# Second convolution in thirds over pairs of strips, and a new order of TensorE's blocks, in a fused window-attention and convolution block

## The chip, the cores and the metric

The kernel runs on one core of a Trainium2 chip. A core has TensorE (PE: matmuls and transposes; its weight loads are shown apart as PEld), VectorE (DVE), ScalarE (ACT), GpSimd (POOL) and SyncE (SP), which issues the DMAs here. Each engine works through its own list of instructions in order and waits on semaphores. The metric is device time in microseconds; before is the median of 3 runs, 1985.03 us (1984.31 to 1985.12).

## The reference

The input is 8 images of 96 channels and 96 x 96 pixels. Attention runs in windows of 8 x 8 pixels with 4 heads of 16; then come a gated 1x1 convolution ("conv1") and a 3x3 convolution ("conv2") with edge padding.

```python
xw = windows(x)                                  # [1152, 64, 96]
xn = (xw - mu) / jnp.sqrt(var + EPS) * ln_w
q, k, v = jnp.split(xn @ qkv_w.T + qkv_b, 3, axis=-1)
scores = jnp.einsum('bhnd,bhmd->bhnm', q, k) / jnp.sqrt(QD) + bias
o = jnp.einsum('bhnm,bhmd->bhnd', softmax(scores), v) @ proj_w.T + proj_b
x = x + image(o)
a, b = jnp.split(conv1x1(x, cw1) + cb1, 2, axis=1)
y = a * jax.nn.sigmoid(b)
y = conv3x3(edge_pad(y), cw2) + cb2
return x + jnp.where(y >= 0, y, 0.1 * y)
```

## The kernel before

An image is cut into 12 strips of 8 rows (`ROWS`), 96 strips in all (`NSTRIP`). A strip has 768 pixels (`TOK`), that is 12 windows or 6 blocks of two windows; halves of it have 384 (`HALF`). All five engines run the same Python loop, `iterations`, unrolled over the strips: iteration g makes one block of every step, each for the strip that the table `BEHIND` names (conv2 works 10 strips behind the load of x). So one iteration is one strip's worth of every step, software-pipelined, and the order of blocks inside an iteration is written out by hand in each engine's `body`. Waits (`after`) name the step and strip whose end is needed; many are left out because a later wait in the same list implies them.

The steps of one strip, on PE unless said: `transpose_in` (L896, six transposes of x to pixels by channels, "T1"); statistics and normalising (DVE, POOL, ACT; L585 is DVE's negated mean, six columns); `transpose_back` (L910, three transposes for each half); `q_and_k_high` and `q_and_k_low` (L922, twelve matmuls of 384 columns that use 64 of the array's columns each); `v_rows` (L953 to L955); `scores` (a bias matmul pair, L986, and 12 small matmuls of 32 rows and 64 columns in `tiles`, L965), whose row maximum DVE reduces (L637); `scores_transposed` (bias pair L1002, and 36 small matmuls, L965); `less_maximum` (L1017, subtracts the maximum, with POOL's diagonal matrix L827); the exponential (ACT L465); `sums` (L1029, 32 columns of the array) and `times_v` (L1043, 32 columns); reciprocal, product and the split of the result in a high and a low part (DVE L647, L656, L665, L673); `project_high` and `project_low` (L1059 to L1070); the residual (DVE L689); a high and a low part of it (ACT L474, POOL L837); `conv1_b` and `conv1_a` (L1077 to L1079, three matmuls for each half); gate (ACT L485) and product (DVE L705), sides (L717), high and low part of y (ACT L509, POOL L850).

Conv2 (L1131) takes a padded strip of 10 rows and 98 columns. SP copies halo rows from the neighbouring strips (`fill_halos`, L329 and L331) and stacks channels of y's low part under the high part (`stack`, L347 to L352: `y_a`, `y_b`, `y_c`), so that 21 matmuls (9 + 9 + 3, with 96-column weights in fp32r) give one half of a strip: 384 columns, 4 rows. Two halves are 42 matmuls, issued in six pieces of seven that stand between other blocks. Each half has a PSUM bank of its own (`BK_CONV2 = (6, 2)`). ACT takes 0.9 Relu of it (L500), DVE adds a tenth of it to the residual (`slope`, L729), POOL adds the Relu part (L863), SP stores the strip (L371) and loads a new x (L362) into one of four slots.

PSUM has eight banks; each block writes the ones named by its `BK_` constant, and the waits ahead of a block are mostly for the bank to have been read.

Of the kernel before, what the change touches and what calls it, by code (L numbers as in the profile page):

```python
# [5 lines left out]
F32 = mybir.dt.float32  # L6
F32R = mybir.dt.float32r
# [53 lines left out]
def build(nc, d, out):  # L61
    ctx = ExitStack()
    with ctx:
# [47 lines left out]
        with ExitStack() as first:  # L111
# [40 lines left out]
        x2 = [sb(f"x2_{i}", [C, TOK], F32) for i in range(SLOTS)]  # L152
        x2_h = sb("x2_h", [C + 1, TOK], F32R)
        y_a = sb("y_a", [128, SLOTS, ROWS + 2, PADW], F32R)
        y_c = sb("y_c", [C + 1, PAIR, ROWS + 2, PADW], F32R)
# [11 lines left out]
        BEHIND = dict(  # L167
            ldx=0, T1=4, bn=2, aggr=2, var=2, rstd=2, shift=2, norm0=4, T2_0=5, xnh0=5, xnl0=3, norm1=5,
            T2_1=5, xnh1=5, xnl1=3, QKh=5, QKl=5, V=5, qh=5, kh=5, ql=3, kl=3, khead=3, qheadh=6, qheadl=3,
            vh=5, S0=6, max0=4, diag0=3, STa0=6, STd0=6, exp0=6, S1=6, max1=4, diag1=3, STa1=6, STd1=6,  # L170
            exp1=6, SUM=6, PV=6, recip=4, on=4, oh=5, ol=5, projh=7, projl=7, x2=5, x2h=7, x2l=5, C1b_0=7,
            C1a_0=7, gate0=7, y0=5, C1b_1=7, C1a_1=8, gate1=8, y1=5, side=5, ya=8, ylow=5, halh=4, hall=4,
            stk=5, cv0=10, cv1=10, cv2=10, cv3=10, cv4=10, cv5=10, relu0=10, leaky0=8, add0=8, relu1=10,
            leaky1=8, add1=8, st=7)
        LONGEST = 10
# [34 lines left out]
        y_a_full = [sem(f"y_a_full{i}") for i in range(SLOTS)]  # L210
        stacked = [sem(f"stacked{i}") for i in range(SLOTS)]
        STACKS = 2 + 3
        B_LOADS, I_LOADS, W_LOADS = 3, 2, 8
        conv2_done = [sem("conv2_done0"), sem("conv2_done1")]
        positive_done = [sem("positive_done0"), sem("positive_done1")]
        slope_done = [sem("slope_done0"), sem("slope_done1")]
        add_done = [sem("add_done0"), sem("add_done1")]
# [3 lines left out]
        def iterations(eng, body):  # L221
            for g in range(NSTRIP + LONGEST + 1):
                body(g // SLOTS, g % SLOTS)

        def strip(turn, phase, behind):
            return turn * SLOTS + (phase - behind)

        def there(s):
            return not isinstance(s, int) or 0 <= s < NSTRIP

        def slot(phase, behind):
            return (phase - behind) % SLOTS

        def uses(turn, phase, behind):

            return turn + (phase - behind) // SLOTS + 1

        def after(eng, semaphore, s):

            if isinstance(s, int):  # L240
                if s < 0:
                    return
                s = min(s, NSTRIP - 1)
            eng.wait_ge(semaphore, s + 1)

        def not_first(step, name, turn, phase):

            s = strip(turn, phase, BEHIND[name])
            if not isinstance(s, int) or s != 0:
                step(turn, phase)  # L250
# [15 lines left out]

        def blocks(ap):
            return ap.rearrange("p (b n) -> p b n", n=N)
# [3 lines left out]
        def _(sp):  # L272
            def x_strip(s):
                return strip_of(d["x"], s)

            def strip_of(t, s):
                v = t.rearrange("b c (r i) w -> b r c (i w)", i=ROWS)
                b, r = s // STRIPS_PER_IMAGE, s % STRIPS_PER_IMAGE
                if isinstance(s, int):
                    return v[b, r]  # L280
                return v[bass.ds(b, 1), bass.ds(r, 1)].rearrange("b r c n -> (b r c) n")
# [28 lines left out]
            def fill_halos(turn, phase, behind, y_tile, slots, split, done):  # L310

                q = strip(turn, phase, behind)
                if not (there(q) or q == NSTRIP):
                    return
                at = q % STRIPS_PER_IMAGE
                here, before = slot(phase, behind) % slots, slot(phase, behind + 1) % slots
                rows = y_tile[0:C, :, :, :].rearrange("p s i w -> p (s i) w").bitcast(F32)
                R = ROWS + 2
                own_first, own_last = R * here + 1, R * before + ROWS
                if isinstance(q, int):  # L320
                    top, bottom = (own_first, own_last) if at == 0 else (own_last, own_first)
                    top, bottom = slice(top, top + 1), slice(bottom, bottom + 1)
                else:
                    inside = (at + (STRIPS_PER_IMAGE - 1)) // STRIPS_PER_IMAGE
                    top = bass.ds(inside * (own_last - own_first) + own_first, 1)
                    bottom = bass.ds(inside * (own_first - own_last) + own_last, 1)
                if there(q):
                    sp.wait_ge(split, q + 1)
                    sp.dma_start(rows[:, R * here:R * here + 1, :], rows[:, top, :]).then_inc(done, 16)  # L329
                if not isinstance(q, int) or q > 0:  # L330
                    sp.dma_start(rows[:, R * before + R - 1:R * before + R, :], rows[:, bottom, :]).then_inc(done, 16)  # L331

            def halos_of_y_a(turn, phase):
                fill_halos(turn, phase, BEHIND["halh"], y_a, SLOTS, y_h_done, halo_h_done)

            def halos_of_y_low(turn, phase):
                fill_halos(turn, phase, BEHIND["hall"], y_low, PAIR, y_l_done, halo_l_done)

            def stack(turn, phase):

                s = strip(turn, phase, BEHIND["stk"])
                if not there(s):
                    return
                i, k = slot(phase, BEHIND["stk"]), slot(phase, BEHIND["stk"]) % PAIR
                halos = 16 * 2 * NSTRIP if isinstance(s, int) and s == NSTRIP - 1 else 16 * (2 * s + 3)
# [871 lines left out]
```

## Time and profile before

| | before |
|---|---|
| median of 3 runs | 1985.03 us |
| profiled execution: time, span | 1980.54 us, 1978.8 us |
| mean granted clock of TensorE | 0.994 |
| PE busy | 1937.6 us, 98% |
| PEld busy | 1430.2 us, 72% |
| DVE busy | 1498.1 us, 76% |
| POOL busy | 1131.9 us, 57% |
| ACT busy | 1051.9 us, 53% |

The span runs from the first to the last instruction; the execution's own time adds 1.7 us. Matmuls overlap in the pipeline, so the duration of one (some 340 ns) is no measure of its cost: the distance from one matmul to the next is, and the chain in order of time shows it, since it cuts the time at the point where each piece hands over to the next. A group like "L1131 x7" there is seven conv2 matmuls in a row. [...]

### The profile page before, as it was taken

The numbers are of one execution on the slowest core, as the hardware profiler recorded it, in microseconds if no ns is written. First come the engines' busy times: TensorE is split into PE (matmuls) and PEld (weight loads), VectorE is DVE, ScalarE is ACT, GpSimd is POOL, SyncE is SP. The second block draws the span as 40 slices with busy tenths as digits, with TensorE's granted clock in tenths as the row PEclk, the third lists the DMA queues.
The fourth block names the chain that finished last, engine by engine and source line by source line (L and its number), as shares of the span: only waits on it lengthen the run. The fifth ranks groups of instructions, "written<-read, shape, count | busy, mean of one in ns | idle before, by whom it ended". The sixth has DMA issues, their size and how long they took to land.

```text
span 1978.8 us, 59930 instructions
## 1 busy us (share of the span) xinstructions
PE 1937.6 (98%) x25558; PEld 1430.2 (72%) x25558; DVE 1498.1 (76%) x3195; ACT 1051.9 (53%) x2123; POOL 1131.9 (57%) x868
## 2 busy tenths in 40 slices
PE   5899999999999999999999999999999999999997
PEld 2577777777777777777777777777777777777776
DVE  5877777777777777777777777777777777777772
ACT  4555555555555555555555555555555555555541
POOL 2556565655565656565655656565556565656562
PEclk8999999999999999999999999999999999999999
DMA  2133333333333333333333333333333333323333
GB/s 91 39 85 92 85 93 86 94 86 94 86 95 85 95 81 97 82 89 90 92 88 84 95 83 93 86 93 86 94 86 94 86 94 83 97 80 92 87 83 106
DMA packets 100239, 174.54 MB, mean 88 GB/s; under 512 B 56227, under 2 KB 56678, under 8 KB 99846
## 3 DMA queue, kind: packets, MB, share of 16 engines
q1 hardware_dynamic: 99974, 170.71, 32.1%
q8 instruction: 202, 3.31, 0.7%
q14 instruction: 63, 0.52, 0.1%
HBM read 31.54 MB, written 28.31 MB: 30 GB/s over the span
## 4 chain that ended last, share of the span: by engine, by line
PE 96%; DVE 1%; DMA 1%; SPq 1%; ACT 1%; issue 0%; POOLq 0%; POOL 0%; DVEq 0%; ACTq 0%
PE psum L1131 38%; PE psum L965 9%; PE psum L922 6%; PE psum L1017 4%; PE psum L1077 4%; PE psum L1002 4%; PE psum L1043 4%; PE psum L910 4%; PE psum L1029 4%; PE psum L1079 3%; PE psum L1078 3%; PE psum L986 3%; PE psum L896 2%; PE psum L1059 2%; PE psum L1060 2%; PE psum L1070 2%
## 5 line engine op out<-in xcount | busy, mean ns | idle before, releaser
L827 POOL TENSOR_TENSOR max_diag<-row_max,consts 128x768 bf16<-128x768 f32 x192 | 290.0, 1531 | 363.0 <-DVE row_max L637 363.0
L1131 PE MATMUL psum<-y_a,w_a 128*96 128x384 f32 x1728 | 389.2, 352 | 5.0 <-DMA y_c<-y_low 3.7
L1131 PE MATMUL psum<-y_b,w_b 128*96 128x384 f32 x1728 | 361.2, 344 | 0.0
L1131 PEld LDWEIGHTS psum<-y_a,w_a 128*96 128x96 f32 x1728 | 259.1, 163 | 90.5 <-issue 63.4
L837 POOL TENSOR_TENSOR x_l<-x,x_h 96x768 fp32r<-96x768 f32 x96 | 173.6, 1808 | 248.2 <-ACT x_h L474 248.2
L1131 PEld LDWEIGHTS psum<-y_b,w_b 128*96 128x96 f32 x1728 | 275.2, 162 | 24.4
L863 POOL TENSOR_TENSOR x<-x,positive 96x384 f32<-96x384 f32 x192 | 193.1, 1006 | 167.8 <-DVE x L729 167.8
L647 DVE RECIPROCAL r_sum<-psum 128x384 f32<-128x384 f32 x96 | 245.5, 2557 | 41.1 <-PE psum L1029 41.1
L637 DVE TENSOR_REDUCE row_max<-psum 128x12 f32<-128x768 f32 x192 | 183.7, 957 | 109.3 <-PE psum L965 98.3
L465 ACT ACTIVATE e_sb<-psum 128x768 f32<-128x768 f32 x192 | 155.8, 811 | 206.4 <-PE psum L1017 206.4
L500 ACT ACTIVATE positive<-psum 96x384 f32<-96x384 f32 x192 | 93.4, 487 | 279.3 <-PE psum L1131 279.3
L405 ACT ACTIVATE xn_t<-psum,shift,rstd 128x96 f32<-128x96 f32 x576 | 204.1, 424 | 2.5
L850 POOL TENSOR_TENSOR y_low<-y,y_a 96x784 f32<-96x784 f32 x96 | 180.4, 1879 | 4.4 <-ACT y_a L509 4.4
L689 DVE SCALAR_TENSOR_TENSOR x<-psum,w,x_in 96x384 f32<-96x384 f32 x192 | 109.3, 609 | 93.4 <-PE psum L1070 93.3
L705 DVE SCALAR_TENSOR_TENSOR y<-gate,psum 96x384 f32<-96x384 f32 x192 | 105.6, 550 | 96.2 <-PE psum L1079 55.1
L418 ACT ACTIVATE xn_h<-psum 96x384 f16<-96x384 f32 x192 | 93.3, 486 | 140.2 <-PE psum L910 140.2
L812 POOL TENSOR_TENSOR q_head_l<-q_l,consts 128x768 f16<-128x768 f16 x96 | 158.6, 1652 | 2.4 <-DVE q_l L606 2.3
L796 POOL TENSOR_TENSOR rstd<-var_eps,neg_half 128x6 f32<-128x6 f32 x96 | 127.6, 1329 | 50.1 <-DVE var_eps L586 50.1
L474 ACT ACTIVATE x_h<-x 96x768 fp32r<-96x768 f32 x96 | 80.9, 843 | 127.7 <-DVE x L689 127.7
L729 DVE SCALAR_TENSOR_TENSOR x<-psum,x 96x384 f32<-96x384 f32 x192 | 105.2, 548 | 55.2 <-ACT positive L500 55.2
L1077 PE MATMUL psum<-x_h,w_h 97*96 97x384 f32 x384 | 137.9, 359 | 3.1 <-DVE r_sum L647 3.1
L1131 PE MATMUL psum<-y_c,w_c 97*96 97x384 f32 (+1 forms) x576 | 133.8, 340 | 0.0
(107 smaller groups left out, 4248.1 us busy)
## 6 DMA issues: line engine op xcount, KB each, us to landing
y_b<-y_a SPq DMA_DIRECT2D x96, 367.5 KB, 3.4
x_in<-in_x SPq DMA_DIRECT2D x96, 288.0 KB, 3.2
out<-x SPq DMA_DIRECT2D x96, 288.0 KB, 2.6
y_a<-y_low SPq DMA_DIRECT2D x96, 122.5 KB, 2.7
y_b<-y_low SPq DMA_DIRECT2D x96, 122.5 KB, 2.6
y_c<-y_low SPq DMA_DIRECT2D x96, 122.5 KB, 2.5
y_c<-y_low SPq DMA_DIRECT2D x96, 122.4 KB, 2.4
y_c<-y_low SPq DMA_DIRECT2D x96, 122.2 KB, 2.3
```

The lines of the kernel that those rows point to most:

```text
L405: last = nc.scalar.activation(xn_t[:, b, :], bank(BK_T1[k], slice(0, 128), slice(C * (b % HB), C * (b % HB) + C)), ACT.Identity, bias=shif ...
L465: nc.scalar.activation(e_sb[:, j, :, :], bank_pair(BK_ST[j], slice(0, HALF)), ACT.Exp, scale=1.0 / SS).then_inc(exp_done[j], 1)
L637: nc.vector.tensor_reduce(row_max[:, 12 * j:12 * j + 12].rearrange("p (k a) -> p k a", k=2), bank_pair(BK_S[j], slice(0, HALF)).rearrange( ...
L647: nc.vector.reciprocal(r_sum[:, :], bank(BK_SUM, slice(0, 128), slice(0, HALF))).then_inc(r_sum_done, 1)
L812: nc.gpsimd.tensor_tensor(q_head_l[:, :, :].rearrange("p b (h n) -> p b h n", h=2), q_l[:, :, :].unsqueeze(2).broadcast_to([128, NB, 2, N] ...
L827: nc.gpsimd.tensor_tensor(max_diag[:, r, :], row_max[:, r].unsqueeze(2).broadcast_to([128, 12, N]), samepos[:, :].unsqueeze(1).broadcast_t ...
L837: nc.gpsimd.tensor_tensor(x2_l[:, :], x2[slot(phase, BEHIND["x2l"])][:, :], x2_h[0:C, :].bitcast(F32), ALU.subtract).then_inc(x2_l_done, 1)
L850: nc.gpsimd.tensor_tensor(y_low[:, i % PAIR, 1:ROWS + 1, :], y[:, :, :], y_a[0:C, i, 1:ROWS + 1, :].bitcast(F32), ALU.subtract).then_inc(y ...
L863: nc.gpsimd.tensor_tensor(x2_s[:, cols], x2_s[:, cols], positive[:, cols], ALU.add).then_inc(add_done[j], 1)
L965: mm = nc.tensor.matmul(bank(first_bank + pair, slice(64 * w, 64 * w + 64), slice(2 * N * n, 2 * N * n + 2 * N)), stationary[r:r + 32, b, ...
L1077: nc.tensor.matmul(o, w1_h[:, wc], x2_h[:, cols], start=True, stop=False)
L1131: mm = nc.tensor.matmul(bank(BK_CONV2[j], slice(0, C), slice(0, HALF)), weights, rhs, start=(m == 0), stop=(m == 2 * TAPS + 2))
```

## The change

An iteration now covers two strips (a pair, `NPAIR = 48`), and every `body` is rewritten for the pair with both strips' blocks in an order of their own; `BEHIND` is gone and strips are named directly (`2 * g - 5`). The tiles of y hold 18 rows (a pair of strips with its halo), three of them for `y_a` instead of four, two for the others as before; `x2` has eight slots in one tensor. Halo copies and stacking are done once per pair, the store writes two strips at once, and x is loaded behind the store.

Conv2 goes over the pair's 16 rows in three thirds of 32 columns: 21 matmuls of 512 columns for each, nine pieces of seven per pair. All three thirds use PSUM bank 5. Relu, slope and add work on thirds of 512. The bias matmuls that opened `scores` and `scores_transposed` are blocks of their own (`scores_bias`, `transposed_bias`), and PE's list puts blocks of one kind side by side. All PSUM banks are assigned anew and the waits rewritten to fit. In the diff, the body is SP's, and the wait on `y_l_done` is in `gated`, half 1.

```diff
+PROWS = 2 * ROWS + 2
+THIRDS, THIRD = 3, W // 3
+NPAIR = NSTRIP // PAIR
+X2_SLOTS = 8
+Y_SLOTS = 3
...
-        y_a = sb("y_a", [128, SLOTS, ROWS + 2, PADW], F32R)
+        y_a = sb("y_a", [128, Y_SLOTS, PROWS, PADW], F32R)
...
-        BK_T1, BK_T2 = (7, 5), (5, 4)
-        BK_Q, BK_K, BK_V = 4, 6, 3
-        BK_S, BK_ST = (0, 2), (0, 0)
-        BK_SUM, BK_PV = 1, 4
-        BK_PROJ = (3, 2)
-        BK_C1_B, BK_C1_A = (6, 1), (0, 7)
-        BK_CONV2 = (6, 2)
+        BK_T1, BK_T2 = (6, 4), (4, 2)
+        BK_Q, BK_K, BK_V = 2, 3, 7
+        BK_S, BK_ST = (2, 0), (6, 0)
+        BK_SUM, BK_PV = 1, 7
+        BK_PROJ = (6, 7)
+        BK_C1_B, BK_C1_A = (3, 0), (3, 2)
+        BK_CONV2 = (5, 5, 5)
...
+            def body(g):
+                halos_of_y_a(g - 3)
+                halos_of_y_low(g - 3)
+                stack(g - 4)
+                store(g - 5)
+                load_x(2 * g + 1)
+                load_x(2 * g)
...
-                nc.scalar.activation(positive[:, HALF * j:HALF * j + HALF], bank(BK_CONV2[j], slice(0, C), slice(0, HALF)),
-                                     ACT.Relu, scale=0.9).then_inc(positive_done[j], 1)
+                nc.scalar.activation(positive[:, q], bank(BK_CONV2[q], slice(0, C), slice(0, 512)).rearrange("p (i w) -> p i w", w=THIRD),
+                                     ACT.Relu, scale=0.9).then_inc(positive_done[q], 1)
...
+                nc.vector.scalar_tensor_tensor(x2_third(p, q), bank(BK_CONV2[q], slice(0, C), slice(0, 512)).rearrange("p (i w) -> p i w", w=THIRD),
+                                               0.1, x2_third(p, q), ALU.mult, ALU.add).then_inc(slope_done[q], 1)
...
+                    after(dve, y_l_done, s - 1)
...
-                        yield w2[:, tap, :], y_tile[:, k, ROWS // 2 * j + tap // 3:ROWS // 2 * (j + 1) + tap // 3, tap % 3:tap % 3 + W]
+                        yield w2[:, tap, :], y_tile[:, k, tap // 3:tap // 3 + PAIR * ROWS, THIRD * q + tap % 3:THIRD * q + tap % 3 + THIRD]
...
+                if piece == 0:
+                    after(pe, slope_done[2], p - 1, NPAIR)
+                    pe.wait_ge(y_a_full[i], 16 * at)
+                if piece == 3:
+                    after(pe, slope_done[0], p, NPAIR)
+                if piece == 6:
+                    after(pe, slope_done[1], p, NPAIR)
...
+                    mm = nc.tensor.matmul(bank(BK_CONV2[q], slice(0, C), slice(0, 512)), weights, rhs,
+                                          start=(m == 0), stop=(m == 2 * TAPS + 2))
```

DVE's new list, shortened to a line per group, with strips counted from 2g (so -5 is the odd strip whose attention ends first): slope 1 (of pair g-6); variance -4; maximum -5, 0; reciprocal -6; product -6; gated -7, 1; `o_high` -6; gated -7, 0; maximum -5, 1; slope 2 (g-6); `o_low` -6; `xn_low` -4; sides -7; residual -6; `k_low`, `q_low`, `k_by_head` -4; statistics, aggregate, variance -3; maximum -4, 0; reciprocal, product, `o_high`, `o_low` -5; slope 0 (g-5); gated -6, 1; residual -5; maximum -4, 1; gated -6, 0; `xn_low` -3, 0; sides -6; `xn_low` -3, 1; `q_low`, `k_low`, `k_by_head` -3; statistics, aggregate -2.

PE's list, before (one strip) and after (one pair):

```python
# before
conv1_a(1); conv2(0); scores(1); transpose_back(0); scores(0); conv2(1); transpose_back(1); conv2(2)
scores_transposed(1); less_maximum(1); project_high; project_low; transpose_in; q_and_k_high
scores_transposed(0); q_and_k_low; less_maximum(0); v_rows; conv2(3); sums; conv2(4); conv2(5)
conv1_a(0); conv1_b(0); times_v; conv1_b(1)
# after: strips counted from 2g, conv2 of pair g-5
scores_transposed(-5, 1); project_high(-6); project_low(-6); q_and_k_high(-4); q_and_k_low(-4)
conv2(0); transpose_in(-3); v_rows(-4); scores_bias(-4, 0); less_maximum(-5, 1); scores(-4, 0)
conv2(1); sums(-5); times_v(-5); conv1_b(-6, 0); conv1_b(-6, 1); conv2(2)
conv1_a(-6, 1); conv1_a(-6, 0); project_high(-5); project_low(-5); scores_bias(-4, 1); scores(-4, 1)
transpose_back(-3, 0); transpose_back(-3, 1); conv2(3); transposed_bias(-4, 0); transposed_bias(-4, 1)
scores_transposed(-4, 1); scores_transposed(-4, 0); less_maximum(-4, 0); q_and_k_high(-3); q_and_k_low(-3)
less_maximum(-4, 1); v_rows(-3); transpose_in(-2); conv2(4); conv2(5); conv1_b(-5, 0); conv1_b(-5, 1)
sums(-4); times_v(-4); scores_bias(-3, 0); scores(-3, 0); conv2(6); conv2(7); conv1_a(-5, 1); conv2(8)
conv1_a(-5, 0); scores_bias(-3, 1); transposed_bias(-3, 0); scores(-3, 1); scores_transposed(-3, 0)
less_maximum(-3, 0); transpose_back(-2, 1); transpose_back(-2, 0); transposed_bias(-3, 1)
```

## Rows read from the trace of the kernel before

**Rows 1.** The page: busy time of the engines, and the chain that ended last by engine.

```profile
PE 1937.6 (98%) x25558; PEld 1430.2 (72%) x25558; DVE 1498.1 (76%) x3195; ACT 1051.9 (53%) x2123; POOL 1131.9 (57%) x868
...
PE 96%; DVE 1%; DMA 1%; SPq 1%; ACT 1%; issue 0%; POOLq 0%; POOL 0%; DVEq 0%; ACTq 0%
```

**Rows 2.** The chain in order of time, one strip: start us, length us, what.

```profile
1000.05 1.41 PE psum L1131 x7
1001.46 0.33 PE psum L910 x3
1001.79 1.25 PE psum L1131 x7
1003.03 0.34 PE psum L1002 x2
1003.38 0.62 PE psum L965 x36
1004.00 0.43 PE psum L1017 x2
...
1005.99 0.77 PE psum L922 x8
...
1009.25 1.30 PE psum L1131 x7
...
1011.34 2.67 PE psum L1131 x14
...
1015.87 0.35 PE psum L1077
...
1018.66 0.29 PE psum L965 x12
1018.95 0.46 PE psum L910 x3
...
1020.03 1.41 PE psum L1131 x7
```

**Rows 3.** Busy by stretch: us, engines PE to POOL, granted clock, DMA share, GB/s.

```profile
1957.00:1960.00 3.00, 3.00 (x11) 2.57 (x11) 0.00 (x0) 0.00 (x0) 0.00 (x0) 0.50 0.41 110
...
46.15:61.13 14.98, 11.79 (x212) 7.02 (x213) 13.04 (x28) 8.07 (x18) 6.66 (x6) 0.89 0.01 2
...
1000.05:1020.03 19.98, 19.98 (x267) 14.82 (x267) 15.49 (x33) 10.88 (x23) 11.78 (x9) 1.00 0.34 89
```

**Rows 4.** Groups by line, 1961.2 to 1963.2, full clock: weight loads of conv2.

```profile
L1131 PEld LDWEIGHTS psum<-y_a,w_a 128*96 128x96 f32 x8 | 1.3, 162 | 0.1
```

**Rows 5.** Groups by line, 1957.65 to 1959.30, half clock: the same loads.

```profile
L1131 PEld LDWEIGHTS psum<-y_a,w_a 128*96 128x96 f32 x6 | 1.7, 276 | 0.3
```

**Rows 6.** Weight loads in order of time, the same stretch.

```profile
1957.42 1.88 PEld L1131 LDWEIGHTS psum<-y_a,w_a 128*96 128x96 f32 x6
```

**Rows 7.** Groups by line, whole run, DVE: busy us, mean ns, idle before.

```profile
L647 DVE RECIPROCAL r_sum<-psum 128x384 f32<-128x384 f32 x96 | 245.5, 2557 | 41.1 <-PE psum L1029 41.1
...
L673 DVE TENSOR_TENSOR o_l<-o_n,o_h 128x384 fp32r<-128x384 f32 x96 | 129.9, 1353 | 0.1
...
L585 DVE TENSOR_SCALAR neg_mean<-mean_var 128x6 f32<-128x6 f32 x96 | 113.3, 1180 | 3.3
...
L729 DVE SCALAR_TENSOR_TENSOR x<-psum,x 96x384 f32<-96x384 f32 x192 | 105.2, 548 | 55.2 <-ACT positive L500 55.2
```

**Rows 8.** DMA issues: KB each, median us from issue to landing.

```profile
x_in<-in_x SPq DMA_DIRECT2D x96, 288.0 KB, 3.2
...
y_c<-y_low SPq DMA_DIRECT2D x96, 122.5 KB, 2.5
```

**Rows 9.** SP's queue in order of time, one strip.

```profile
1000.46 0.94 SPq L362 DMA_DIRECT2D x_in<-in_x  x1
1004.95 0.51 SPq L329 DMA_DIRECT2D y_low<-y_low  x1
...
1008.64 2.91 SPq L352 DMA_DIRECT2D y_c<-y_low  x3
```

More of the change, by code:

```diff
@@ L209, in build, with there, after @@
         halo_h_done, halo_l_done = sem("halo_h_done"), sem("halo_l_done")
-        y_a_full = [sem(f"y_a_full{i}") for i in range(SLOTS)]
-        stacked = [sem(f"stacked{i}") for i in range(SLOTS)]
+        y_a_full = [sem(f"y_a_full{i}") for i in range(Y_SLOTS)]
+        stacked = [sem(f"stacked{i}") for i in range(Y_SLOTS)]
         STACKS = 2 + 3
         B_LOADS, I_LOADS, W_LOADS = 3, 2, 8
[L214 to L217, printed above, removed]
+        conv2_done = [sem(f"conv2_done{i}") for i in range(THIRDS)]
+        positive_done = [sem(f"positive_done{i}") for i in range(THIRDS)]
+        slope_done = [sem(f"slope_done{i}") for i in range(THIRDS)]
+        add_done = [sem(f"add_done{i}") for i in range(THIRDS)]
         block = ctx.enter_context(nc.Block())
         def iterations(eng, body):
[L222 to L250, printed above, removed]
+            for g in range(NPAIR + LONGEST + 1):
+                body(g)
+        def there(s, count=NSTRIP):
+            return 0 <= s < count
+        def after(eng, semaphore, s, count=NSTRIP):
+            if s >= 0:
+                eng.wait_ge(semaphore, min(s, count - 1) + 1)
         def bank(b, rows, cols):
@@ L314, in fill_halos @@
+            def fill_halos(p, y_tile, slots, split, done):
+                if not (there(p, NPAIR) or p == NPAIR):
                     return
[L315 to L322, printed above, removed]
-                else:
-                    inside = (at + (STRIPS_PER_IMAGE - 1)) // STRIPS_PER_IMAGE
-                    top = bass.ds(inside * (own_last - own_first) + own_first, 1)
-                    bottom = bass.ds(inside * (own_first - own_last) + own_last, 1)
@@ L327, in fill_halos @@
[L327 to L337, printed above, removed]
@@ L339, in stack @@
-            def stack(turn, phase):
-                s = strip(turn, phase, BEHIND["stk"])
-                if not there(s):
+                here, before = p % slots, (p - 1) % slots
+                edge = p % PAIRS_PER_IMAGE == 0
+                rows = y_tile[0:C, :, :, :].bitcast(F32)
+                if p < NPAIR:
+                    sp.wait_ge(split, 2 * p + 1)
+                    src = rows[:, here, 1] if edge else rows[:, before, PROWS - 2]
+                    sp.dma_start(rows[:, here, 0], src).then_inc(done, 16)
+                else:
+                    sp.wait_ge(split, NSTRIP)
@@ L343, in stack, with halos_of_y_a, halos_of_y_low @@
+                if p > 0:
+                    src = rows[:, before, PROWS - 2] if edge else rows[:, here, 1]
+                    sp.dma_start(rows[:, before, PROWS - 1], src).then_inc(done, 16)
+            def halos_of_y_a(p):
+                fill_halos(p, y_a, Y_SLOTS, y_h_done, halo_h_done)
+            def halos_of_y_low(p):
+                fill_halos(p, y_low, PAIR, y_l_done, halo_l_done)
+            def stack(p):
+                if not there(p, NPAIR):
                     return
-                i, k = slot(phase, BEHIND["stk"]), slot(phase, BEHIND["stk"]) % PAIR
@@ L969, in tiles, with scores_bias @@
                 return mm
[L971 to L973 removed]
+            def scores_bias(s, j):
                 if not there(s):
@@ L1101, in conv1_a, with products @@
+            def conv1_a(s, j):
+                if not there(s):
+                    return
+                if j == 0:
+                    after(pe, gate_done[0], s)
+                if j == 1:
+                    if s % PAIR == 1:
+                        after(pe, max_done[0], s + 2)
                 conv1(j, 0, BK_C1_A[j]).then_inc(conv1_done[j], 1)
-            def products(j, i):
-                for w2, y_tile, k in ((w2_a, y_a, i), (w2_b, y_b, i % PAIR)):
+            def products(q, p):
+                for w2, y_tile, k in ((w2_a, y_a, p % Y_SLOTS), (w2_b, y_b, p % PAIR)):
@@ L1112, in conv2 @@
-            def conv2(turn, phase, piece):
-                s = strip(turn, phase, BEHIND[f"cv{piece}"])
-                if not there(s):
+                    yield w2_c[0:r, row, :], y_c[0:r, p % PAIR, row:row + PAIR * ROWS, THIRD * q:THIRD * q + THIRD]
+            def conv2(p, piece):
+                if not there(p, NPAIR):
                     return
-                i, at = slot(phase, BEHIND[f"cv{piece}"]), uses(turn, phase, BEHIND[f"cv{piece}"])
-                j = piece // 3
+                i, at, q = p % Y_SLOTS, p // Y_SLOTS + 1, piece // 3
```

664 lines of the change are left out of this document (360 added, 304 removed).

## The prediction

> **What bounds the kernel now.** I read the page's first part and its chain first, then the chain in order of time for one strip from the middle of the run, then a stretch at half clock, then the other engines. TensorE (PE) is busy 98% of the span and 96% of the chain that ended last is PE [rows 1]. In the chain by time the same block (seven matmuls of conv2 behind `scores`, whose matmuls use 32 rows and 64 columns of the array, "tiles" below) comes at 1000.05 and again at 1020.03: one strip takes 20.0 us, and everything in it is PE, row after row [rows 2]. So it is PE's own sequence that sets the pace: 96 x 20.0 = 1920 of the 1978.8 us span; the other 58.8 are start, filling and draining. DVE is next with 15.5 us of each 20.0 [rows 3].
>
> Two kinds of loss are to be seen inside PE's sequence. **First, the pace of conv2.** [...] At full clock a weight load of conv2 takes 162 ns [rows 4]; it can start only when the matmul before it has started, so 162 plus a hand-over of 16 makes 178. Late in the run, behind a wait for a DMA, the granted clock is 0.50 (1.2 GHz) [rows 3]. There the loads take 276 ns each [rows 5] and six of them, each starting with a matmul, span 1.88 us [rows 6]: (1.88 - 0.276) / 5 = 321 ns from one to the next, and 384 columns at 1.2 GHz are 320. At half clock the matmul sets the pace and nothing is added to its columns; at full clock the load does. **Second, the price of changing the array's shape.** Compare equal blocks in [rows 2] by what ran ahead of them. Conv2's seven: 1.25 against 1.41 behind 32-row tiles (0.17 more) and 1.30 behind `v_rows` (0.06); fourteen behind `sums`: 2.67 against 14 x 0.178 (0.18). Three transposes: 0.33 behind conv2, 0.46 behind tiles (0.13). `less_maximum`: 0.43 behind tiles, against 0.34 for the same shape behind conv2 (0.10). The first conv1 matmul behind `times_v`: 0.35 (0.18). Tiles themselves: 36 take 0.62 and 12 take 0.29, so 0.0137 each and 0.125 to enter. Q and K: eight take 0.77, four pairs of 384 columns at 0.162, so 0.12 to enter. Changes between full-array kinds (conv2, conv1, projection, transposes, biases) cost about nothing.
>
> **The change, part by part. (1) Conv2 in thirds.** A pair of strips has 2 x 42 = 84 matmuls of 384 columns now and 63 of 512 then; the columns are the same 32,256. Before: 84 x 0.178 = 14.95 us. [...] 63 x 0.216 = 13.61: **1.34 us less per pair**. No row has 512 columns of this type. Bounds: if the 18 ns beside the 160 belong to every matmul, 231 ns, 14.55, gain 0.40; if they grow with the columns, 237 ns, gain 0. I take 216, because at half clock there is no extra at all [rows 5, 6]. [...]
>
> **(2) Order of blocks.** Per pair before: 8 entries into tiles (1.00), their exits 2 x (0.17 + 0.13 + 0.10 + 0.12) = 1.04, Q/K entries and two exits each 2 x 0.32 = 0.64, `v_rows` 0.12, `sums` and `times_v` apart, entry 0.13 (as tiles) and exit 0.18 each, 2 x 0.62 = 1.24: 4.04. After: the bias matmuls stand apart from the tiles, and tiles come in 6 groups (0.75) with exits to projection, conv2, conv2 (0.17 each), transposes (0.13) and twice `less_maximum` (0.10): 0.84; Q and K in one block per strip: entries 0.24, exits 0.17 and 0.10, 0.51; `v_rows` 0.06; `sums` and `times_v` joined: 2 x 0.18 in, 0.18 and 0.10 out, 0.64. Sum 2.80: **1.24 less per pair**. Four of these neighbours (K/Q to conv2, `sums` to `times_v`, `v_rows` to a bias, `times_v` to a bias) are in no row; with each from 0 to 0.18 the gain is 1.0 to 1.5. Pair: 40.0 - 1.34 - 1.24 = **37.4 us**.
>
> **(3) Waits that the new order brings.** I laid the blocks of the new order end to end with these durations (T1 of the odd strip ends at 5.1 us, its predecessor's `sums` at 9.1, the first third of conv2 at 12.5, T1 of the even strip begins at 21.8, conv2 ends at 33.7) and looked at what stands behind each PE wait. The first of these sums: tiles 0.62, projection 6 x 0.178 + 0.17, Q and K 6 x 0.162 + 0.12, conv2 1.51 + 0.17, T1 (`transpose_in`, six transposes) 0.5: 5.1; then `v_rows` 0.56, bias 0.34, `less_maximum` 0.34, tiles 0.29, conv2 1.68, `sums` 0.8: 9.1. All three thirds share PSUM bank 5, so a third waits until ACT's Relu and DVE's slope have read the one before. Their own time, 0.55 for the slope [rows 7] and no more for the Relu, scaled by columns to 0.73 each, 1.5 us, lies under conv1, projection, a bias, tiles and transposes: 3.5 us (1.06 + 1.06 + 0.33 + 0.29 + 0.79). But slope of third 0 is queued on DVE behind reciprocal, product, `o_high` and `o_low` of the odd strip: 2.56, 0.55 (taken as the slope's), at most 1.35, 1.35 [rows 7], then 0.73: 5.6 to 6.5 us from the end of `sums`; PE has 6.7 until it wants the second third. `project_low` of that strip wants `o_low` after 5.2 us, DVE gives it after 4.9 to 5.8. So 0 to 0.6 us of waiting per pair; I take 0, since GpSimd has nothing to run there until that slope, and `o_low` is long only beside GpSimd (rival D). Behind a waiting `project_low` stand PE's whole queue and, for DVE, the residual.
> x: `load_x` of an even strip is issued on SP behind the one of the odd strip, which waits for `residual` at about 16.5; with 3.2 to landing [rows 8] and up to 0.94 for each of the two issues [rows 9] it is there at 20.7 to 21.6, PE wants it at 21.8. Stack DMAs: from the first halo of `y_low` to the landing of the last `y_c` piece it is 1008.64 + 2.91 + 2.5 - 1004.95 = 9.1 us [rows 8, 9]; a pair's transfers have 1.8 times a strip's bytes. In the layout `y_low` of the neighbouring pair is ready at 25.8 and conv2 wants the stack 14.2 us later. I take 11.1 (issues as now, landing 1.8 times); the end where all scales is 16.4, which would cost 2.2 us per pair. The store, two strips at once, has eight slots of `x2` and hides. Halos halve. ACT, DVE and POOL lose a little: three 512-column steps for four of 384; DVE stays at about 30.8 of 37.4 us.
>
> **(4) Start and end.** Without conv2, strips run at DVE's pace: 15.0 us with DVE at 13.0 and PE at 11.8 [rows 3]. The new pipeline has six such strips instead of about four: 3 us each, 6. At the end two pairs of conv2 stand alone, with five waits of about 1.5 on bank 5, 8 us. So 14 us more (bounds 5 and 30).
>
> **Sum.** 48 x 2.58 = 124, less 14: 110 us. The profiled execution took 1980.5, so 1870.5; the median of the runs, 1985.0, is 4.5 above that execution, so **1875 us**.
>
> **Rivals. A, forecast:** as above, 1850 to 1895 with the bounds of order, ends and the 0 to 0.6 us. **B, the 512-column matmul keeps the overhead:** 231 to 237 ns, 0.94 to 1.34 us per pair more, 45 to 64: 1920 to 1939. For it: load and columns are nearly equal at full clock, so [rows 2] alone cannot tell them apart; against it: [rows 5, 6]. [...] **C, new waits:** DVE, the stack or x is late by 0.5 to 2 us per pair, 24 to 96 us: 1899 to 1971. For it: spares of 0.2 to 1 us by my layout; against: DVE has 6 us of slack per pair. **D, slower:** DVE becomes the bound in the run between T1 and the second third. A DVE step on six columns, `neg_mean`, takes 1.18 us, and `o_low` 1.35 against the slope's 0.55 for as many columns [rows 7]: steps that read and write SBUF alone stand still while GpSimd finishes an instruction, 0.8 to 1.1 us each time. If the new order puts more of them beside GpSimd, bank 5 and `project_low` pass the delay to PE, and the kernel is slower from 2.3 us per pair onward (110 / 48), that is from 3.3 us of added DVE time with the 1 us of spare. Three more such waits per strip, 1 us each, are 6 us per pair, 5 on the path: 240 less 110, 2115. Against: the two longest already wait now, and GpSimd's load doesn't grow.
>
> **How the numbers follow.** A 0.60, B 0.14, C 0.16, D 0.07, about no change 0.03 (C and D's edge). The range reaches over A and B and the nearer half of C: 1845 to 1945; it leaves out D, the rest of C, and a little below. Faster by over 0.2%, about what a measurement of this kernel can tell from no change, 0.90; within it 0.03; slower 0.07.
>
> **What would show it.** In the chain by time, seven conv2 matmuls of 512 columns entered from equal work take 1.51 us (B: 1.62 to 1.66); the same block returns after 37.4 us; entry prices stay 0.1 to 0.18 and there are fewer of them; idle ahead of conv2, of `project_low` and of T1 stays under 0.6 us per pair (C: the wait table names DVE's slope, a y_c or an x_in DMA there). D would show as PE busy under 90% with DVE's slope or `o_low` as releaser. I am wrong if PE's sequence sums to something else than 37.4, or if idle time enters it.

## The result, and the profile after

The changed kernel takes 1965.14 us (median of 4 runs, 1964.88 to 1967.6), the kernel before 1984.88 us in the same comparison: a ratio of 0.9904, with a 95% interval of 0.9887 to 0.9921. It is faster, by some 20 us; 110 were forecast (1875 us, range 1845 to 1945). The direction came true, the size did not, and the range missed.

| | before | after |
|---|---|---|
| profiled span | 1978.8 us | 1963.2 us |
| pair of strips, steady state | 39.96 us | 39.10 us (forecast 37.4) |
| span less 48 pairs | 60.7 us | 86.4 us |
| conv2 per pair | 84 x 0.178 = 14.95 us | 63 x 0.2435 = 15.34 us (forecast 13.61) |

The page of the kernel after: busy time, and the chain that ended last by engine (answers to [rows 1]).

```profile
PE 1902.6 (97%) x24550; PEld 1297.9 (66%) x24550; DVE 1470.7 (75%) x3147; ACT 998.6 (51%) x2075; POOL 1116.8 (57%) x820
...
PE 93%; DVE 2%; POOL 1%; SPq 1%; DMA 1%; ACT 1%; issue 1%; POOLq 0%; ACTq 0%; DVEq 0%
```

PE is still what bounds the kernel. Its sequence over one pair stands in the chain in order of time of the kernel after (start us, length us, what; L1169 is conv2, L1096 the projection, L978 the tiles, L934 Q and K, L1113 conv1), which answers to [rows 2]:

```profile
1002.45 0.18 PE psum L1096
...
1004.96 1.71 PE psum L1169 x7
...
1008.90 1.10 PE psum L934 x12
...
1011.51 3.42 PE psum L1169 x14
...
1017.88 0.29 PE psum L978 x12
1018.17 3.57 PE psum L1169 x14
...
1022.27 1.71 PE psum L1169 x7
...
1028.00 0.34 PE psum L1096
...
1030.33 1.90 PE psum L1169 x7
...
1034.22 1.88 PE psum L1169 x7
...
1037.55 0.35 PE psum L1113
...
1038.78 1.70 PE psum L1169 x7
...
1041.55 0.18 PE psum L1096
```

The same projection block comes at 1002.45 and at 1041.55: a pair takes 39.10 us. Seven conv2 matmuls entered from work of their own shape take 1.70 to 1.71 us, 243.5 ns each. The forecast wanted 1.51 here and rival B 1.62 to 1.66: it is dearer than both. The entry prices are the old ones: 0.17 behind tiles (1.88), 0.18 for conv1 behind `times_v` (0.35); one that no row of before showed, conv2 behind Q and K, is 0.19 (1.90).

The stretch of that pair and the two stretches of the start in which the kernels part (columns as in [rows 3]); first the kernel after:

```profile
1002.45:1041.55 39.10, 39.10 (x512) 26.84 (x512) 30.39 (x66) 20.61 (x44) 23.28 (x17) 1.00 0.31 82
...
60.00:97.00 37.00, 29.76 (x489) 19.33 (x488) 28.53 (x67) 20.75 (x43) 17.93 (x13) 0.95 0.08 20
97.00:131.00 34.00, 26.67 (x424) 16.96 (x424) 26.40 (x60) 17.56 (x37) 19.51 (x14) 0.90 0.30 77
```

and the kernel before:

```profile
60.00:97.00 37.00, 30.28 (x535) 19.44 (x534) 33.76 (x70) 24.07 (x53) 23.63 (x18) 1.00 0.20 51
97.00:131.00 34.00, 34.00 (x457) 24.89 (x459) 26.53 (x62) 18.21 (x36) 19.63 (x14) 1.00 0.33 88
```

In the steady state PE has no idle time at all. At the start it has: the kernel before is in its steady state from 97 us on, the kernel after from 131 us. Four of PE's waits in the kernel after, from the table over the whole run (us in total, times, longest):

```profile
PE psum L1169 <- DVE x L713: 7.7, 6, 1.5
...
PE psum L1001 <- DVE r_sum L634: 6.1, 3, 3.5
...
PE psum L1169 <- DMA y_c<-y_low: 3.5, 1, 3.5
...
PE psum L1113 <- POOL x_l L836: 3.4, 2, 1.7
```

None recurs 48 times, as a wait of the steady state would. The first and the third lie behind 1890 us, the others in the first 131 us. The other terms of the sum, by group, DMA issues and conv2's weight loads in the steady state (answers to [rows 7], [rows 8] and [rows 4]):

```profile
L713 DVE SCALAR_TENSOR_TENSOR x<-psum,x 96x512 f32<-96x512 f32 x144 | 98.5, 684 | 72.5 <-ACT positive L481 66.9
...
x_in<-in_x SPq DMA_DIRECT2D x96, 288.0 KB, 3.6
...
y_c<-y_low SPq DMA_DIRECT2D x48, 220.5 KB, 4.7
```

```profile
L1169 PEld LDWEIGHTS psum<-y_b,w_b x1104: 161/163/167, 199.9 to 1795.4; 128*96 128x96 f32 x184
```

So the balance is 48 x (39.96 - 39.10) = 41.3 us won, 86.4 - 60.7 = 25.7 us given back, 15.6 us in all. Two questions follow: why does a matmul of 512 columns take 243.5 ns, with loads of the same length as before? And did the order of blocks win what it should?

### The profile page after: what moved, and what is told of

Same layout as the page of the kernel before. It is cut to its first block, busy times and chain, and to the rows that moved or that the text cites. A ratio compares the mean times of both kernels' runs of the same rounds, so it can differ in the third digit from the quotient of the medians.

```text
span 1963.2 us, 56954 instructions
## 1 busy us (share of the span) xinstructions
PE 1902.6 (97%) x24550; PEld 1297.9 (66%) x24550; DVE 1470.7 (75%) x3147; ACT 998.6 (51%) x2075; POOL 1116.8 (57%) x820
## 4 chain that ended last, share of the span: by engine, by line
PE 93%; DVE 2%; POOL 1%; SPq 1%; DMA 1%; ACT 1%; issue 1%; POOLq 0%; ACTq 0%; DVEq 0%
PE psum L1169 38%; PE psum L978 8%; PE psum L934 5%; PE psum L1054 4%; PE psum L1113 4%; PE psum L1065 4%; PE psum L922 4%; PE psum L1001 3%; PE psum L1115 3%; PE psum L1027 3%; PE psum L1114 3%; PE psum L1078 3%; PE psum L904 2%; PE psum L1096 2%; PE psum L1097 2%; PE psum L1106 2%
## 5 line engine op out<-in xcount | busy, mean ns | idle before, releaser
L861 POOL TENSOR_TENSOR x<-x,positive 96x512 f32<-96x512 f32 x144 | 195.5, 1358 | 376.4 <-DVE x L713 376.4
L1169 PE MATMUL psum<-y_a,w_a 128*96 128x512 f32 x1296 | 373.4, 421 | 11.3 <-DVE x L713 7.7
L1169 PE MATMUL psum<-y_b,w_b 128*96 128x512 f32 x1296 | 354.2, 406 | 0.0
L1169 PEld LDWEIGHTS psum<-y_b,w_b 128*96 128x96 f32 x1296 | 211.6, 163 | 92.5
L1169 PEld LDWEIGHTS psum<-y_a,w_a 128*96 128x96 f32 x1296 | 194.5, 163 | 104.1 <-issue 17.6
L481 ACT ACTIVATE positive<-psum 96x512 f32<-96x512 f32 x144 | 85.4, 593 | 184.1 <-PE psum L1169 184.1
L713 DVE SCALAR_TENSOR_TENSOR x<-psum,x 96x512 f32<-96x512 f32 x144 | 98.5, 684 | 72.5 <-ACT positive L481 66.9
L1113 PE MATMUL psum<-x_h,w_h 97*96 97x384 f32 x384 | 134.8, 351 | 7.3 <-POOL x_l L836 3.4
L489 ACT ACTIVATE y_a<-y 96x784 fp32r<-96x784 f32 x96 | 82.2, 856 | 101.3 <-DVE y L701 101.3
L1115 PE MATMUL psum<-x_l,w_h 96*96 96x384 f32 x384 | 130.8, 341 | 0.0
L1114 PE MATMUL psum<-x_h,w_l 97*96 97x384 f32 x384 | 129.7, 338 | 0.0
```

The source lines that it names most:

```text
L861: nc.gpsimd.tensor_tensor(x2_third(p, q), x2_third(p, q), positive[:, q], ALU.add).then_inc(add_done[q], 1)
L1113: nc.tensor.matmul(o, w1_h[:, wc], x2_h[:, cols], start=True, stop=False)
L1114: nc.tensor.matmul(o, w1_l[:, wc], x2_h[:, cols], start=False, stop=False)
L1115: return nc.tensor.matmul(o, w1_h[0:C, wc], x2_l[:, cols], start=False, stop=True)
L1169: mm = nc.tensor.matmul(bank(BK_CONV2[q], slice(0, C), slice(0, 512)), weights, rhs, start=(m == 0), stop=(m == 2 * TAPS + 2))
```

## The experiments

There were two theories of the 178 ns of a matmul of 384 columns before: the weight load sets the pace (mine), or the matmul itself takes them. The traces give the granted clock as a share of the full one and name no frequency. At 0.50 conv2's matmuls follow each other in 320 to 321 ns with 384 columns ([rows 6] and the matmuls beside them) and in 426 to 427 with 512 (the kernel after, at its end): 1.2 columns per ns, for which the prediction's 1.2 GHz stands. Half of that, 160 and 213 ns, is an estimate for full clock; wherever 160, 213 or the 18 ns beside 160 stand here, in the prediction or in the expectations, they rest on it. In all that follows the time of a matmul is the median distance, in the trace, from the end of one conv2 matmul to the end of the next, between 0.2 and 1.8 ms. Where nothing else is said, a variant has one run.

**Shorter weight loads.** All but the first matmul of each accumulation use 80 of the 96 output channels, in the kernel before and in the kernel after; the other 16 channels of conv2 are not summed up.

```diff
-mm = nc.tensor.matmul(bank(BK_CONV2[j], slice(0, C), slice(0, HALF)), weights, rhs,
+mm = nc.tensor.matmul(bank(BK_CONV2[j], slice(0, C if m == 0 else 80), slice(0, HALF)),
+                      weights[:, 0:C if m == 0 else 80], rhs,
```

> The kernel before with 80 instead of 96 weight columns in 20 of conv2's 21 matmuls of each half (the last 16 output channels lack those terms). Theory L384 (at 384 columns the load loop, 162 + 16 = 178 ns, sets the pace, as I predicted): the load falls to 136 to 145 and the matmul takes over at 163 ns, a strip takes 20.0 - 40 x 0.015 = 19.4 us, the run about 1925. The rival (the matmul itself takes 178 ns at 384 columns): 178 stays, 20.0 us, about 1985.

> The changed kernel with 80 instead of 96 weight columns in 20 of conv2's 21 matmuls (the last 16 output channels lack those terms). A load takes 163 ns now for 96 columns, so 136 to 145 for 80. Theory L (the load sets the pace, 243 = load + 80): 217 to 226 ns per matmul, the pair 1.0 to 1.6 us shorter. Theories R and T: 243 ns as before, the pair 39.1 us, the run about 1965.

The kernel before with 80 columns takes 1982.26 us (as it is, run beside it: 1980.52); the kernel after with 80 takes 1965.8 us. Conv2's weight loads of the kernel before with 80 columns (ns: least, median, most), and its chain:

```profile
L1131 PEld LDWEIGHTS psum<-y_b,w_b x1440: 147/148/152, 202.0 to 1793.9; 128*80 128x80 f32 x180
```

```profile
1010.65 1.29 PE psum L1131 x7
...
1012.73 2.66 PE psum L1131 x14
1018.48 1.25 PE psum L1131 x7
```

A load is 14 ns shorter, and seven matmuls still take 1.25 us and fourteen behind `sums` 2.66, as in [rows 2]. My theory falls already for 384 columns: the load lies under the matmul and was never the bound. The records show why 162 + 16 looked right: in the kernel before, none of the 3570 conv2 loads between two conv2 matmuls starts ahead of the matmul before its own; it starts 2 ns behind that one's start (median), takes 162 ns, and its own matmul starts 14 ns after its end, 178 in all. With 80 columns it takes 148 ns and the 14 become 27: the hand-over was not a fixed sum but waiting time. In the kernel after, too, loads fall from 163 to 150 ns while matmuls stay at 243 to 244.

**How the columns lie.** A third reads 16 runs of 32 columns, rows 98 words apart. Here conv2 reads the same number of columns in other patterns, so its values are not the reference's; a different one in each third.

```diff
+RUNS = [(1, 512, 512, True), (4, 128, 294, True), (8, 64, 98, True)]     # runs, columns, pitch, taps' shifts
...
-yield w2[:, tap, :], y_tile[:, k, tap // 3:tap // 3 + PAIR * ROWS, THIRD * q + tap % 3:THIRD * q + tap % 3 + THIRD]
+yield w2[:, tap, :], runs_of(y_tile[:, k], q, PADW * (tap // 3) + THIRD * q + tap % 3)
```

> The changed kernel, but conv2's moving operand is read in other runs, so conv2 computes other sums: the first third as one run of 512 columns, the second as 4 runs of 128 (pitch 294), the third as 8 runs of 64 (pitch 98), instead of 16 runs of 32. Now a matmul of 512 columns follows the next by 243.5 ns (seven take 1.70 us). Theory R (each short run costs, (243.5 - 213) / 16 = 1.9 ns): one run 216 (seven: 1.51), 4 runs 221 (1.55), 8 runs 228 (1.60). Theory T (fp32r streams slower per column, whatever the runs): 243 in all three (1.70). Theory L (the weight load still sets the pace): 243 in all three. By R the pair takes 39.1 - 21 x (0.0275 + 0.0225 + 0.0155) = 37.7 us, the run about 1897; by T and L 39.1 and 1965.

The second kernel had `[(16, 32, 96, False), (32, 16, 49, False), (2, 256, 500, True)]`:

> The changed kernel with other runs again (conv2 computes other sums): the first third 16 runs of 32 that start at the tile's first column with a pitch of 96 words, so 384 bytes, without the taps' shifts; the second 32 runs of 16 (pitch 49, no shifts); the third 2 runs of 256 (pitch 500, with shifts). Theory R: 243 ns (seven 1.70 us) if the number of runs alone counts and less if their odd starts count; 32 runs 274 ns (1.92); 2 runs 217 to 220 (1.53). Theories T and L: 243 in all three (1.70). By R with the number alone the pair takes 39.1 + 21 x (0 + 0.0305 - 0.025) = 39.2 us.

The third had `[(16, 32, 96, 'tap'), (16, 32, 98, False), (16, 32, 104, False)]`, where `'tap'` shifts by the tap's column alone:

> The changed kernel with 16 runs of 32 in all thirds (conv2 computes other sums): the first third with a pitch of 96 words and only the taps' column shift of 0, 1 or 2 words, the second with a pitch of 98 and no shift, the third with a pitch of 104 and no shift. Pitch 96 without shift took 231.5 ns, the kernel's own reads (pitch 98, shifts) 243.5. If a run costs more where it crosses one more line of 64 bytes: first third 231 for shift 0 and 243 for shifts 1 and 2; second 241 to 243; third (every other run off a line) 237. If only the pitch counts: 231, 243, about 231 to 243. If only the shift counts: 231 and 243, 231, 231.

And one took 12 of the 16 rows, 384 columns, in all matmuls but the first of an accumulation (`rhs[:, 0:12, :]`; the other rows lack the sum):

> The changed kernel, with 20 of conv2's 21 matmuls cut to 384 columns, 12 runs of 32 (the last four rows of each pair lack those terms). If a matmul of this type costs its columns at full clock, 18 ns, and about 0.75 ns for each run that starts off a line: 160 + 18 + 9 = 187 ns (seven: 1.31 us), the pair 39.1 - 60 x 0.0565 = 35.7 us, PE with waits added perhaps 36 to 37. If 178 is a floor at 384 columns whatever the runs: 178. If the cost is in proportion to the columns: 183.

| runs x columns, pitch in words | ns per matmul | in kernel (us) |
|---|---|---|
| 1 x 512 | 232 | 1945.73 |
| 2 x 256, pitch 500 | 233 | 1960.37 |
| 4 x 128, pitch 294 | 236 | 1945.73 |
| 8 x 64, pitch 98 | 240 | 1945.73 |
| 16 x 32, pitch 98 (kernel after; also without shifts) | 243 | 1965.14; 1964.05 |
| 16 x 32, pitch 96, shift 0; pitch 104 | 231; 233 | 1960.37; 1964.05 |
| 16 x 32, pitch 96, shifts 1 and 2 | 266 and 267 | 1964.05 |
| 32 x 16, pitch 49 | 265 | 1960.37 |
| 12 x 32, pitch 98 (384 columns) | 184 | 1814.95 |
| 4 x 96, pitch 98 (384 columns, kernel before) | 178 | 1984.88 |
| 1 x 384 (conv1, not conv2, in the kernel after: L1113 to L1115) | 175 to 178 | 1965.14 |

The chain in order of time of the kernel with 1, 4 and 8 runs: 14 of four runs, seven of eight runs, seven of one run.

```profile
1003.37 3.31 PE psum L1181 x14
...
1013.97 1.69 PE psum L1181 x7
...
1030.26 1.63 PE psum L1181 x7
```

Two pieces of the kernel with pitches 96, 98 and 104 (fourteen at pitch 98 without shifts, seven at pitch 104), then one of the kernel with 12 runs of 32:

```profile
1012.62 3.41 PE psum L1183 x14
...
1023.23 1.63 PE psum L1183 x7
```

```profile
1035.90 1.28 PE psum L1169 x7
```

Two parts are to be seen. The first stands beside the columns even in one run, by the estimates of 213 and 160: 232 - 213 = 19 ns at 512 columns, and 16 at the 384 of conv1 (176 - 160). From 384 to 512 columns the time grows by some 56 ns, where half of what 128 columns more take at clock 0.50, (427 - 320) / 2, is 53; with runs of 32 at pitch 98 it grows by 59 (184 to 243). So the extra is not simply a fixed sum: it lies between rival B's two forms, the same for every matmul or in proportion to the columns. For 12 runs of 32 a fixed 18 ns with its runs wanted 187 and proportion 183; 184 was measured. The second part, 0 to 35 ns in these patterns, changes with where the runs begin. A cost of 1.9 ns for each run missed (it wanted 216 for one run). With the same 16 runs, a pitch of 96 or 104 words adds nothing, 98 adds 12, and a pitch of 96 with every run moved by one or two words adds 35. So it is not the number of runs alone. At pitch 98 the shifts make no difference in this type, though (243 with and without). The lines of 64 bytes that the expectation tried are not shown: with them the shifts at pitch 96 wanted 243 and pitch 104 wanted 237, and 266 to 267 and 233 were measured. So I have no rule for it, and leave it open.

**The type.** The same pattern read as 16-bit numbers, the upper halves of the same words, weights and pixels alike:

```diff
+weights, rhs = weights.bitcast(BF16)[:, 1:2 * C:2], rhs.bitcast(BF16)[:, :, 1:2 * THIRD:2]
```

> The changed kernel, with conv2's operands read as bf16 from the upper halves of the same words (coarser products; same addresses, 512 columns in 16 runs of 32, step 2). If the extra over 213 ns belongs to the fp32r type: 216 ns (seven: 1.51 us), the pair 37.4 us, as I had predicted. If runs that start off a line cost on their own: 216 + 11 = 227. If any stream of 512 columns has it: 243.

The time is 1964.99 us; loads take 124 ns instead of 163, matmuls 243 in the median. By the taps' shifts that is 241 to 242 without one or with two words, and 260 with a shift of one word, where the fp32r matmuls of the kernel after take 242 to 244 with any shift. So at these addresses neither the 16-bit type nor, once more, the shorter load makes conv2 cheaper. But these 16-bit numbers still lie 4 bytes apart. The next kernel reads numbers side by side in two thirds (other pixels and halves of words):

```diff
+if q == 0: return flat[:, first:first + 256].bitcast(BF16)                                  # one run, step 2 bytes
+if q == 1: return tile[:, row:row + PAIR * ROWS, col:col + THIRD // 2].bitcast(BF16)         # 16 runs, step 2 bytes
+return flat[:, first:first + 512].bitcast(BF16)[:, 1:1024:2]                                # one run, step 4 bytes
```

> The changed kernel with conv2 in 16-bit type, where the 512 columns of the first two thirds lie side by side: third 0 reads one run of 512 with a step of 2 bytes, third 1 reads 16 runs of 32 with a step of 2 bytes at the tiles' pitch (392 bytes, with the taps' shifts), third 2 one run of 512 with a step of 4 bytes. Conv2's values are not the reference's: it reads halves of words and other pixels. Two sources of the 18 ns that stood beside the columns in all runs so far. If they come from reading with a step of 4 bytes: third 0 takes 214 to 218 ns per matmul, third 1 the same plus 0 to 12, third 2 the 232 of one run of fp32r; pair 39.1 less 21 x (0.027 + 0.021 + 0.012) = 1.3, so 37.8 us, time 1904 us (1895 to 1915). If every matmul of this many columns has them: 232, 232 to 244 and 232 ns, pair 38.6, time 1942 us (1935 to 1950).

The time is 1902.22 us (kernel before beside it: 1981.5) and the pair 37.67 us, as the first of the two sources would have it (1904 and 37.8). The chain in order of time: seven of third 0, then fourteen and seven of third 2 (the fourteen enter from tiles).

```profile
1009.84 1.52 PE psum L1180 x7
...
1027.62 3.31 PE psum L1180 x14
1031.47 1.59 PE psum L1180 x7
```

Third 0 takes 216 ns per matmul, third 1 216 in two taps of three and 232 in the other (mean 220), third 2 228. Third 0 and third 2 have the same type, the same loads and one run each: the 12 ns between them come with the step of 4 bytes in which the columns are read. The 216 of the forecast is the time of 16-bit numbers side by side; conv2's 32-bit words take 243.

**The order alone.** Conv2 back in four quarters of 384 columns, all in bank 5, in the changed kernel's order of blocks (10 and 11 matmuls where three pieces of seven stood, 21 in one piece, then 14 and 7); Relu, slope and add by quarters.

```diff
-conv2(g - 5, 0)  ...  conv2(g - 5, 1)  ...  conv2(g - 5, 2)  ...  conv2(g - 5, 3)
+conv2(g - 5, 0, 0, 10)  ...  conv2(g - 5, 0, 10, 11)  ...  conv2(g - 5, 1, 0, 10)  ...  conv2(g - 5, 1, 10, 11)
-conv2(g - 5, 4); conv2(g - 5, 5)  ...  conv2(g - 5, 6); conv2(g - 5, 7)  ...  conv2(g - 5, 8)
+conv2(g - 5, 2, 0, 21)  ...  conv2(g - 5, 3, 0, 14)  ...  conv2(g - 5, 3, 14, 7)
```

> The new order alone, with conv2 as before: a pair's conv2 in four quarters of 4 rows x 96 columns (84 matmuls of 384 columns, all in bank 5), their Relu, slope and add as before on 384 columns and placed where each quarter ends. The earlier runs gave 178 ns per matmul of 384 columns in 4 runs and 243.5 for 512 in 16 runs, both with 80 weight columns too, so the load sets neither. Theory S (the thirds made conv2 dearer, 63 x 0.2435 = 15.34 against 84 x 0.178 = 14.95 us per pair, and all of the gain is the order's): the pair takes 39.1 - 0.39 = 38.7 us, the run 1965 - 19 = 1946, 0.980 of before. Rival (fewer, longer matmuls do help, or the order needs the thirds' longer spacing for its waits): 39.1 us or more, 1965 or slower.

1984.31 us, a ratio of 1.0012 (1.0001 to 1.0022): no faster than before, though a matmul takes 178 ns again, with all quarters in one bank, so the shared bank had not made the thirds dear. The pair is 39.40 us, not the 38.7 of theory S. Over 48 pairs that still gains 27 us on 39.96, but start and end take 1980.5 - 48 x 39.40 = 89 us (60.7 before) and give it back. The waits of PE and the chain in order of time in this kernel show what holds the pair up:

```profile
PE psum L915 <- DVE xn_l L577: 25.2, 45, 0.6
```

```profile
1012.27 1.98 PE psum L1148 x11
1014.29 0.04 issue
1014.34 0.49 ACT positive L469
1014.86 0.55 DVE x L697
1015.41 0.47 DVE xn_l L577
1015.87 0.65 DVE y L690
1016.52 0.47 DVE xn_l L577
1016.99 0.04 issue
1017.03 1.17 PE psum L915 x12
```

I had put the slope of the second quarter ahead of `xn_low` on DVE. Q and K need `xn_low`, and it now stood behind a conv2 block that PE had just ended: 0.6 us of idle PE in nearly every pair (45 waits). The slope is wanted only at the third quarter, so it can stand behind:

```diff
-slope(g - 5, 1); xn_low(2 * g - 3, 0); sides(2 * g - 6); xn_low(2 * g - 3, 1)
+xn_low(2 * g - 3, 0); sides(2 * g - 6); xn_low(2 * g - 3, 1); slope(g - 5, 1)
```

> Conv2 in four quarters of 384 columns in the new order of blocks, as in the run with quarters before, with one edit: on VectorE the multiplication that frees bank 5 for the third quarter stands behind both halves of the normalised strip's low part, instead of ahead of them. Theory S (the order of blocks gains about 1.25 us per pair, thirds give 0.39 of it back): a pair of strips takes the 40.0 us of the kernel before less 1.25, so 38.7 to 38.8 us, the 0.6 us that TensorE waited in each pair at the Q and K products goes to under 0.1, and the time is 48 x 38.75 + 89 = 1949 us (1943 to 1956). Rival: the wait only moves to the third quarter or to VectorE's next step, the pair stays at 39.2 to 39.4 us and the time at 1978 to 1985 us. If thirds were not dearer than quarters, this kernel would not come out below the changed kernel's 1965 us.

1956.25 us (1952.5 to 1957.18; 1981.91 beside it), a ratio of 0.9867 (0.985 to 0.9883), below the interval of the changed kernel (0.9887 to 0.9921): faster than both. In its chain Q and K come without a wait, and a pair takes 38.74 us:

```profile
1006.63 1.10 PE psum L915 x12
...
1009.24 3.75 PE psum L1148 x21
...
1025.94 1.10 PE psum L915 x12
```

Twenty-one matmuls take 3.75 us, 178 ns each. The pair is as forecast for this run; the time came out just above its range (1943 to 1956), since start and end take 1955.4 - 48 x 38.74 = 95.9 us in the profiled execution where I had put 89. Thirds and quarters now stand in the same order of blocks, and thirds are dearer by 39.10 - 38.74 = 0.36 us per pair, near the 0.39 that conv2's matmuls add up to.

## Why the prediction missed

**Part 1, conv2 in thirds: wrong.** The step that failed is "at full clock the load does": that the weight load sets the pace of 384 columns, so that a longer matmul sheds the 18 ns. With shorter loads 178 stays. With that step fell the term 63 x 0.216: no run shows 216 ns for conv2's own reads, which take 243.5; it was my estimate, and only 16-bit numbers side by side took it. Conv2 did not win 1.34 us per pair but lost 15.34 - 14.95 = 0.39. The miss of 63 x 0.0275 = 1.73 us per pair explains the pair of 39.1 instead of 37.4 by itself, and is 83 us of the 94 that are missing. The runs split the 27.5 ns: 12 for columns 4 instead of 2 bytes apart (216 to 228), 4 for 32-bit instead of 16-bit numbers (228 to 232), 11.5 for 16 runs of 32 at pitch 98 instead of one run (232 to 243.5). The bounds, 231 and 237 ns, were too narrow as well: both took it that 512 columns are read as 384 are, but runs of 32 columns are dearer than runs of 96 (12 x 32 took 184 where 4 x 96 took 178).

The inference from half clock was the trap. "At half clock the matmul sets the pace and nothing is added", so I took the 18 ns for the load's. But at half clock 384 columns take 320 ns, and a limit below that is out of sight, be it the load, 276 ns there [rows 5], or the reading of the columns. The kernel after shows it: behind the wait for a DMA at its end the granted clock is 0.50, and six matmuls of 512 columns follow each other there in 426 to 427 ns, 512 / 384 of the 320 and nothing more, though at full clock this very pattern takes 243.5, 30 more than half of 427. Two views of that stretch: the weight loads in order of time, each starting with a matmul (1917.21 - 1916.79 = 0.42), and the busy times with the granted clock.

```profile
1915.93 0.70 PEld L1169 LDWEIGHTS psum<-y_a,w_a 128*96 128x96 f32 x2
1916.79 0.28 PEld L1169 LDWEIGHTS psum<-y_a,w_a 128*96 128x96 f32 x1
1917.21 0.70 PEld L1169 LDWEIGHTS psum<-y_a,w_a 128*96 128x96 f32 x2
```

```profile
1915.40:1917.00 1.60, 1.58 (x4) 1.15 (x5) 0.00 (x0) 0.00 (x0) 0.61 (x1) 0.50 0.99 273
```

**Part 2, order of blocks: right in its sum.** 1.24 us per pair were forecast. With thirds, 39.96 - 39.10 + 0.39 = 1.25; with quarters, 39.96 - 38.74 = 1.22. The entry prices are the same in front of seven matmuls and of fourteen and at either matmul length (0.16 to 0.19), and fewer entries are worth what they cost.

**Part 3, waits: right in the steady state.** PE idles nowhere between the start and 1890 us. The slope takes 684 ns (0.73 assumed), x lands after 3.6 us (3.2), y_c after 4.7 (4.5 = 1.8 x 2.5). That the cover is thin, as rival C had it, the kernel with quarters shows: one DVE step in another place cost 0.6 us per pair.

**Part 4, start and end: too small.** 14 us were forecast, 5 to 30 as bounds; 25.7 were measured. The end came as said: five waits on bank 5 of 1.465 us each, 7.3 us (8 forecast). The start did not. "Strips run at DVE's pace" failed: from 60 to 97 us DVE is busy 28.53 of 37.00 us and PE 29.76; PE waits in turn for the reciprocal, for `x_l`, for the maximum, so the strip's path through all engines sets the pace. That the order, made for strips with conv2 between the steps, is to blame is my reading; no run tested it. In the first 131 us PE works 88.9 us against 100.2 before (the busy times of four stretches added up), 11.3 us less; most of that lies between 97 and 131 us (26.67 against 34.00), where the kernel before already runs without a wait. A lower granted clock from 60 to 131 us, 0.95 and 0.90 where it was 1.00, adds by estimate at most 37 x 0.05 + 34 x 0.10 = 5 us. The 2 us left over I did not trace.

**The rivals.** B was right that the 512-column matmul keeps the overhead, the larger part of the miss (232 - 216 of the 27.5 ns), with 0.14 as its chance; its 1920 to 1939 lacked the runs' part and the longer start. What the overhead is made of it did not say. C and D did not occur. What D says of steps beside GpSimd is in the trace of before for the steps it names: `neg_mean` takes 171 to 172 ns in the 3 strips with no GpSimd instruction beside it and 1215 (median) in the other 93, where it ends 26 to 32 ns behind such an instruction; `o_l` takes 557 ns once without and 1.36 us (median) with one. It does not hold for every step on SBUF alone: DVE's aggregates (L576) take 147 to 173 ns with GpSimd busy or not. The chances of the sign held; the 0.60 on the forecast rested on one inference that a second reading of the same rows could have overturned.

## What to carry over

- When a pace is explained by one of two nearly equal candidates (a load of 162 ns and columns of 160 by the estimate from half clock), shorten one and look. The slower clock told nothing here: at 0.50 the pace, 320 and 427 ns, went with the columns alone, and the 18 and 30 ns of full clock were not to be seen.
- What a larger matmul saves is only what is fixed per matmul, and here that was less than the 18 ns of 178: in one run the extra over the estimates of 160 and 213 is 16 ns at 384 columns and 19 at 512. The shape of its reads cost more here than that saved: 512 columns in 16 short runs took 243 ns, in one run 232.
- Regrouping blocks won about the prices of the shape changes that it removed (1.22 to 1.25 us per pair of 1.24), where no wait entered. A step that frees a bank belongs directly ahead of who needs it, behind steps that others wait for earlier.

## What the runs showed of the hardware that I had not expected

- Reading the moving columns 4 bytes apart costs 12 ns per matmul of 512 columns against 2 bytes apart (16-bit type, full clock: 228 against 216); 32-bit words take 232.
- Where the runs of a read pattern begin is worth 0 to 35 ns in a matmul of 512 columns in fp32r (pitch 96, 98 and 104 words: 231, 243 and 233; pitch 96 moved by a word: 266). At clock 0.50 pitch 98 takes 426 to 427 ns, 512 / 384 of the 320 of the kernel before, so nothing of it shows there.
- A shorter weight load changed nothing: 178 ns stayed with 148 instead of 162 (before), 243 with 150, or 124 in 16 bits, instead of 163 (after).
